# The first loads, spans and exponents of an item, begun in the last turns of the item before

## The chip, the core and the metric

One core of a Trainium2 chip runs the whole program. The metric is the device time in microseconds of one execution; lower is better. The engines are named as in the profile: PE (TensorE matmuls), PEld (its weight loads), DVE (VectorE), ACT (ScalarE), POOL (GpSimd), SP (SyncE, which issues most of the DMAs). A small q behind a name means the engine's sequencer: waits, register arithmetic and branches.

## The reference, cut to what matters

A normalised input of 8192 rows of 512 goes through a recurrent attention with 16 heads of 32, and through an FP8-rounded product beside it. The recurrence is what the phase of this study restructures:

```
def step(S, inp):
    qt, kt, vt, at, gft = inp
    bs1 = einsum('bhk,bhkv->bhv', kt, S)
    S1 = S + at[..., :, None] * bs1[..., None, :]
    S2 = exp(gft)[..., None] * S1
    bs2 = einsum('bhk,bhkv->bhv', kt, S2)
    S3 = S2 + at[..., :, None] * bs2[..., None, :] + kt[..., :, None] * vt[..., None, :]
    o = einsum('bhk,bhkv->bhv', qt, S3)
    return (S3, o)
```

The outputs are then interleaved with two rows of zeros each and only the last 8192 of the 24576 rows are kept, so `o` is needed for the last 2731 steps alone; the earlier steps only move the state.

## The kernel before

Four phases run one behind the other: `project` (twice), `chunks`, `chain_states` and `finish`. The change touches `chunks` alone. It cuts time into chunks of 16 steps, and makes for each chunk a linear map of the state. An **item** is 2048 steps of four heads, that is 128 chunks; there are 16 items (0 to 15). An item has eight **pieces** of 256 steps, and one pass through the eight is the item's eight **turns** (p = 0 to 7).

Three stages of three neighbouring items run in the same turns: `make` of item i, `solve` (the triangular inverse) of item i-1, `out` of item i-2. In a turn p:

- SP loads a piece of the scratch tensor into one of three buffers `src` (`load`, L786), stores what `make` made (`out_right`, L793 to L801), brings it back two items later (`load_left`, L810 to L813, which also brings the inverse `c_tt`; `load_decay`, L821) and stores the maps (`out_maps`, L828). SP works down a list in order, and each entry first waits for a semaphore.
- DVE runs `front(i, p+1)` (two subtractions, `c_dm` at L1012 and `c_he` at L1013, that give the spans of the next piece), then `back(i, p)` (L1045 to L1072: products, then three transposes), then a share of the solve's rounds (L770, L772), then `read_q` (items 8 to 15) and `finish_maps` (L1088, L1091) of the piece before.
- ACT runs `exponents(p+1)` (four exponentials and a copy, L922 to L926) between reading PE's results (`read_y`, `read_products`, `read_maps`).
- PE waits for the left rows of `back` (L1056), then runs `products`, `y_products` (L1185) and `map_products`.
- POOL makes one diagonal per piece, `c_gi` (L906).

At an item's end PE transposes the solved lanes (L1234), ACT copies eight banks of them (`c_ttr`, L975), DVE writes eight banks of the next triangles (`c_tl`, L1148), ACT four more (L984). At an item's start, ahead of the eight turns, SP issues `load(i, 0)` and `load(i, 1)`, DVE runs `front(i, 0)` and then, as the first work of turn 0, `front(i, 1)`, and ACT runs `exponents(0)`; only then can `back(i, 0)` begin.

Every engine runs the same list of items through `run` and `turns`: items 0 and 1 are written out, items 2 to 7 are a loop (loop 1), 8 and 9 another (loop 2, with the queries), 10 to 15 a third (loop 3, with the queries in the outputs too), and the two items of the drain are written out. The loops' branch is at L742. A buffer of `src` is freed by `back` of the last piece that lay in it: pieces 0, 3 and 6 share one, 1, 4 and 7 another, 2 and 5 the third.

Of the kernel before, what the change touches and what calls it, by code (L numbers as in the profile page):

```python
# [28 lines left out]
NP = QT // PT  # L29
# [617 lines left out]
def chunks(nc, sems, ctx, consts, scratch):  # L647
# [83 lines left out]

        return i * (NP // 2) + p // 2

    def turns(body):

        for i in range(2):
            body(i, False, True, i > 0, False, False)
        return [(2, NOQ, False, False), (NOQ, NOQ + 2, True, False), (NOQ + 2, ITEMS, True, True)]

    def run(eng, body):  # L740
        for a, b, has_q, out_q in turns(body):
            with eng.Fori(a, b) as i:  # L742
                body(i, has_q, True, True, True, out_q)
        body(ITEMS, True, False, True, True, True)
        body(ITEMS + 1, True, False, False, True, True)

    def loads(i, p):

# [30 lines left out]
    with nc.Block() as block:  # L779
        @block.sync  # L780
        def _(sp):
# [46 lines left out]
                sp.dma_start(dst_t[:, :, p * PU:(p + 1) * PU, :].rearrange("a p u x -> p (a u x)"),  # L828
                             mb[:, p % 2, 0:PU * (MBQ if out_q else MBN)]).then_inc(store2[p % 2], 16)

            def body(i, has_q, make, solve, out, out_q):
                if make:
                    load(i, 0, has_q)
                    load(i, 1, has_q)
                if out:
                    sp.wait_ge(tt_ready, i - 2 + 1 + 1)
                    settle(sp, passed_sp)
                    for b in range(2):
                        sp.wait_ge(store1[b], (i - 2 + 1) * (NP // 2 * 48) + 1)
                        settle(sp, passed_sp)  # L840
                    load_left(i - 2, 0)
                    load_decay(i - 2, 0, out_q)
                    load_decay(i - 2, 1, out_q)
                for p in range(NP):
                    if make:
                        if p + 2 < NP:
                            load(i, p + 2, has_q)
                        if p:
                            out_right(i, p - 1, has_q)
                    if out:  # L850
                        if p + 1 < NP:
                            load_left(i - 2, p + 1)
                        if p:
                            out_maps(i - 2, p - 1, out_q)
                            if p + 1 < NP:
                                load_decay(i - 2, p + 1, out_q)
                if make:
                    out_right(i, NP - 1, has_q)
                if out:
                    out_maps(i - 2, NP - 1, out_q)  # L860
# [7 lines left out]
        @block.gpsimd  # L868
        def _(pool):
            n = [0]  # L870

            def link(ins):
                n[0] += 1
                ins.then_inc(pool_setup, 1)
                pool.wait_ge(pool_setup, n[0] + 1)

            for t in (lqx, rr[1], vm, tl, rec, qg):
                link(pool.memset(t[:], 0.0))
            for t in (lmask, qmask, cmask):
                link(pool.memset(t[:], 1.0))  # L880
            link(pool.memset(eye[:], 0.0))
            link(pool.affine_select(out=tl[:], in_=tl[:], compare_op=ALU.not_equal, fill=1.0, base=0,
                                    pattern=[[0, HG], [1, MI], [-1, MI]], channel_multiplier=0))
            link(pool.affine_select(out=lmask[:], in_=lmask[:], compare_op=ALU.is_gt, fill=0.0, base=0,
                                    pattern=[[1, CH], [-1, CH]], channel_multiplier=0))
            for h in range(HG):
                r = slice(h * HD, (h + 1) * HD)

                link(pool.affine_select(out=eye[r], in_=eye[r], compare_op=ALU.not_equal, fill=1.0, base=0,
                                        pattern=[[-1, HD]], channel_multiplier=1))  # L890
                link(pool.affine_select(out=qmask[r], in_=qmask[r], compare_op=ALU.is_ge, fill=0.0, base=1,
                                        pattern=[[2, CH]], channel_multiplier=-1))

                link(pool.affine_select(out=qmask[r, SUB:CH], in_=qmask[r, SUB:CH], compare_op=ALU.is_ge, fill=0.0,
                                        base=-CH, pattern=[[0, SUB]], channel_multiplier=1))
                link(pool.affine_select(out=cmask[r], in_=cmask[r], compare_op=ALU.is_ge, fill=0.0,
                                        base=CH - 1, pattern=[[0, SUB]], channel_multiplier=-1))
            pool.sem_inc(setup, 1)

            def body(i, has_q, make, solve, out, out_q):  # L900
                for p in range(NP):
                    if out:
                        jo = (i - 2) * NP + p
                        pool.wait_ge(qg_in[p % 2], (pair(i - 2, p) + 1) * 16 + 1)
                        pool.wait_ge(mb_ready, jo + 1)
                        pool.tensor_tensor(gi[:, p % 2], eye[:].unsqueeze(1).to_broadcast([P, PU, HD]),  # L906
                                           qg2[:, p % 2, 0:PU].unsqueeze(2).to_broadcast([P, PU, HD]), ALU.mult)\
                            .then_inc(gi_ready, 1)

            run(pool, body)  # L910

        @block.scalar
        def _(act):
            def body(i, has_q, make, solve, out, out_q):
                yw = RWQ if out_q else HD

                def exponents(p):
                    j = i * NP + p
                    b = p % 2
                    act.wait_ge(span_ready, j + 1 + 1)  # L920
                    act.wait_ge(rows_ready, j + 1)
                    act.activation(en[:], dm[:, b], ACT.Exp, scale=-1.0)  # L922
                    act.activation(dm[:, b], dm[:, b], ACT.Exp)
                    act.activation(ff[:], src[:, p % NB, GO:QO], ACT.Exp)
                    act.activation(he[:, b], he[:, b], ACT.Exp).then_inc(exps, 1)
                    act.activation(vm[:, :, 1], src[:, p % NB, VO:GO], ACT.Copy).then_inc(vm_ready, 1)  # L926
# [26 lines left out]
                        act.activation(mbv(b, False)[:, us], psM[half][:].rearrange("p (u x) -> p u x", x=2 * HD), ACT.Copy)\  # L953
                           .then_inc(m_read, 1)

                if make:
                    exponents(0)
                for p in range(NP):
                    if out:
                        read_y(p, 0)  # L960
# [2 lines left out]
                    if out:  # L963
                        read_y(p, 1)
                    if make and p + 1 < NP:
                        exponents(p + 1)
                    if out:
                        read_maps(p, 0)
                        read_maps(p, 1)
# [23 lines left out]
        def _(dve):  # L993
# [116 lines left out]
                dve.copy_predicated(out=recv[:, :, HD + SUB:RWQ], data=qcs[:, b],  # L1110
                                    mask=cmask[:].bitcast(U32).unsqueeze(1).to_broadcast([P, PU, SUB])).then_inc(aq_free, 1)

            def body(i, has_q, make, solve, out, out_q):
                if make:
                    front(i, 0)
                ch = Chain(dve, dve_solve, i - 1, SOLVE_STEPS) if solve else None
                for p in range(NP):
                    if make:
                        if p + 1 < NP:
                            front(i, p + 1)  # L1120
                        back(i, p, has_q)
                    if solve:
                        if p == 0:
# [31 lines left out]
        def _(pe):  # L1155
            heads = [slice(h * HD, (h + 1) * HD) for h in range(HG)]

            def body(i, has_q, make, solve, out, out_q):
                yw = RWQ if out_q else HD

                if solve or out:
# [562 lines left out]
```

## Time and profile before

| | us |
|---|---|
| median of 3 runs (lowest, highest) | 4631.01 (4629.02, 4631.1) |
| the profiled execution, its own time | 4640.81 |
| its span, first to last instruction | 4639.1 |
| phase `chunks` in the span, DVE's first to last use of `c_src` and `c_tl` | about 1159 to 3520, with the drain to 3720 |
| busy in the whole span: PE, DVE, ACT, POOL | 2977.7, 2860.3, 1470.0, 779.3 |

The span leaves out 1.7 us of the execution's own time. Times in the rows count from the span's start. The chain of work that ended last, as the profile gives it, reaches back only through the last phase, so the rows below are taken from `chunks` directly.

### The profile page before, as it was taken

The page shows a single profiled execution, that of the slowest core. Times are in us where ns is not written, and L with a number is a line of the kernel's source. Part 1 is how long each engine was busy: PE and PEld are TensorE (multiplying, and loading weights), DVE is VectorE, ACT ScalarE, POOL GpSimd, SP SyncE. Part 2 cuts the span into 40 slices and gives each one's busy share as a digit, 9 for nine tenths or more (in the row PEclk, how much of TensorE's full clock was granted, in tenths as well). Part 3 has the DMA queues.
Part 4 walks back from the last instruction along what each step waited for, and adds up shares of the span by engine and source line. Part 5 has one row for each costly group of instructions (what it writes and reads, how often), then busy time and mean ns, then how long its engine had stood idle before and what let it go on. Part 6 is the DMA issues. An engine that isn't in the chain of part 4 may idle for free. (4 is left out here: it accounts for less than half of the span.)

```text
span 4639.1 us, 261841 instructions
## 1 busy us (share of the span) xinstructions
PE 2977.7 (64%) x116308; PEld 2218.0 (48%) x116324; DVE 2860.3 (62%) x6063; ACT 1470.0 (32%) x2639; POOL 779.3 (17%) x392
## 2 busy tenths in 40 slices
PE   5999499995436555555555566656566667667454
PEld 2434144442435555555554556555556555566222
DVE  4555334432778877779888877887887044445333
ACT  3666245552223233222332333333332200000342
POOL 3666246545000000000000000000000000000000
PEclk9999699997556667666776777777777755567677
DMA  2333223322426555555554655655555544566221
GB/s 77 126 118 102 99 83 121 120 84 101 145 83 204 171 189 172 176 179 178 186 179 165 210 187 193 218 171 193 198 188 182 177 135 136 187 189 208 77 82 47
DMA packets 410457, 700.24 MB, mean 151 GB/s; under 512 B 55908, under 2 KB 267792, under 8 KB 410193
## 3 DMA queue, kind: packets, MB, share of 16 engines
q1 hardware_dynamic: 393045, 685.83, 44.7%
q10 hardware_dynamic: 17148, 11.37, 0.8%
q8 instruction: 107, 1.75, 0.2%
q14 instruction: 157, 1.29, 0.1%
HBM read 338.63 MB, written 324.88 MB: 143 GB/s over the span
## 5 line engine op out<-in xcount | busy, mean ns | idle before, releaser
L1174 PE MATMUL c_psD<-c_lqx,c_rr 32*32 32x32 f32 (+1 forms) x16384 | 492.9, 244 | 979.7 <-DVEq L1056 963.9
L1174 PEld LDWEIGHTS c_psD<-c_lqx,c_rr 32*32 32x32 f32 x16384 | 456.1, 145 | 993.8 <-issue 993.8
L906 POOL TENSOR_TENSOR c_gi<-c_eye,c_qg 128x512 f32<-128x512 f32 x128 | 158.3, 1241 | 2398.9 <-DMA c_qg<-qg_scr 2398.9
L1174 PE MATMUL c_psC<-c_lqx,c_r 32*32 32x16 f32 (+1 forms) x16384 | 482.6, 213 | 5.0 <-issue 5.0
L1174 PEld LDWEIGHTS c_psC<-c_lqx,c_r 32*32 32x32 f32 x16384 | 469.2, 150 | 5.8 <-issue 5.4
L941 ACT ACTIVATE c_ysb<-c_psY 128x256 f32<-128x256 f32 (+1 forms) x256 | 113.9, 445 | 1124.1 <-PE c_psY L1185 1122.5
L770 DVE TENSOR_TENSOR c_tmp<-c_tl 128x120 f32<-128x120 f32 (+14 forms) x480 | 426.5, 889 | 56.7 <-DVE c_rec L1072 42.2
L772 DVE TENSOR_TENSOR c_tl<-c_tl,c_tmp 128x120 f32<-128x120 f32 (+14 forms) x480 | 430.6, 897 | 16.6
L1185 PE MATMUL c_psY<-c_rc,c_tt 32*32 32x32 f32 (+1 forms) x16384 | 292.6, 238 | 84.6 <-DMA c_rc<-rec_scr 60.8
L1185 PEld LDWEIGHTS c_psY<-c_rc,c_tt 32*32 32x32 f32 x16384 | 261.4, 141 | 103.8 <-issue 94.9
L1205 PE MATMUL c_psB<-c_ld,c_ysb 32*32 32x32 f32 x8192 | 281.5, 205 | 24.9 <-issue 24.9
L1198 PE MATMUL c_psM<-c_ysb,c_ld 32*32 32x48 f32 x8192 | 282.3, 220 | 15.6 <-issue 12.3
L1207 PE MATMUL c_psB<-c_ld,c_ysb 32*16 32x32 f32 x8192 | 279.7, 199 | 0.0
L1205 PEld LDWEIGHTS c_psB<-c_ld,c_ysb 32*32 32x32 f32 x8192 | 261.2, 112 | 16.3 <-issue 16.3
L1207 PEld LDWEIGHTS c_psB<-c_ld,c_ysb 32*16 32x16 f32 x8192 | 244.8, 101 | 11.0 <-issue 11.0
L1198 PEld LDWEIGHTS c_psM<-c_ysb,c_ld 32*32 32x32 f32 x8192 | 235.2, 116 | 24.8 <-issue 21.4
L1407 PE MATMUL s_psP<-s_S,s_m 32*32 32x32 f32 x8192 | 175.9, 238 | 81.4 <-DVE s_S L1361 43.8
L1407 PE MATMUL s_psP<-s_S,s_mo 32*32 32x32 f32 x8192 | 159.7, 227 | 95.6 <-DMA s_mo<-mq_scr 75.4
L1526 ACT ACT_TABLE_LOAD x22 | 28.2, 1283 | 583.6 <-PEq L93 580.6
L1407 PEld LDWEIGHTS s_psP<-s_S,s_m 32*32 32x32 f32 x8192 | 147.3, 143 | 109.9 <-issue 107.9
L1361 DVE TENSOR_TENSOR s_S<-s_m,s_psP 128x64 f32<-128x64 f32 x512 | 112.1, 221 | 135.5 <-PE s_psP L1407 130.3
L1201 PE MATMUL c_psM<-c_ysb,c_ld 32*32 32x32 f32 x8192 | 184.6, 207 | 8.1 <-issue 3.2
(292 smaller groups left out, 7026.3 us busy)
## 6 DMA issues: line engine op xcount, KB each, us to landing
lv_scr<-c_lv SPq DMA_DIRECT2D x128, 512.0 KB, 4.7
c_ld<-lv_scr SPq DMA_DIRECT2D x256, 256.0 KB, 2.9
mq_scr<-c_mb SPq DMA_DIRECT2D x64, 896.0 KB, 5.3
s_mo<-mq_scr SPq DMA_DIRECT2D x64, 896.0 KB
rec_scr<-c_rec SPq DMA_DIRECT2D x128, 384.0 KB, 3.2
c_rc<-rec_scr SPq DMA_DIRECT2D x256, 192.0 KB, 2.9
c_src<-src_scr SPq DMA_DIRECT2D x64, 656.0 KB, 6.9
c_src<-src_scr SPq DMA_DIRECT2D x64, 528.0 KB, 4.5
```

Source lines behind the costliest of these rows:

```text
L770: ch.link(eng.tensor_tensor(t, col, row, ALU.mult))
L772: ch.link(eng.tensor_tensor(acc, acc, t, ALU.add))
L906: pool.tensor_tensor(gi[:, p % 2], eye[:].unsqueeze(1).to_broadcast([P, PU, HD]), qg2[:, p % 2, 0:PU].unsqueeze(2).to_broadcast([P, PU, HD ...
L941: act.activation(ysb[:, half, 0:RB * yw], psY[:, 0:RB * yw], ACT.Copy).then_inc(y_read, 1)
L1174: last = nc.tensor.matmul(ps[r, o:o + n], rr[k][r, u], lqx[r, u, x:x + n], start=True, stop=True)
L1185: last = nc.tensor.matmul(psY[r, u * yw:(u + 1) * yw], tt[r, half, u], rc2[r, half, u * RWQ:u * RWQ + yw], start=True, stop=True)
L1198: nc.tensor.matmul(psM[half][r, y:y + RWQ], l[r, 0:HD], ysb[r, half, y:y + RWQ], start=True, stop=True)
L1201: nc.tensor.matmul(psM[half][r, 2 * y:2 * y + HD], l[r, 0:HD], ysb[r, half, y:y + HD], start=True, stop=True)
L1205: nc.tensor.matmul(psB[half][r, u * 2 * HD:u * 2 * HD + HD], ysb[r, half, y:y + HD], l[r, HD:2 * HD], start=True, stop=True)
L1207: last = nc.tensor.matmul(psB[half][h * HD:h * HD + CH, u * 2 * HD + HD:(u + 1) * 2 * HD], ysb[r, half, y + HD:y + RWQ], l[r, HD:2 * HD], ...
L1361: dve.tensor_tensor(S[:, b, gs], tile[:, par, gs, c * w + b0:c * w + b0 + HD], psP[f][:, 0:NF * HD].rearrange("p (g v) -> p g v", v=HD), A ...
L1407: last = nc.tensor.matmul(psP[f][r, (g % NF) * HD:(g % NF + 1) * HD], tile[r, par, g, c * w:c * w + HD], S[r, a, g], start=True, stop=True)
```

## The change

`run` no longer takes its stretches from `turns`: items 7 and 15 are now written out as well, each behind a loop that ends one item earlier. Each body gets `next_q`, which says whether a next item is made and whether it has queries. In turn 6 SP issues `load(i+1, 0)` and in turn 7 `load(i+1, 1)`, ahead of that turn's `out_right`. In turn 7 DVE runs `front(i+1, 0)` ahead of `back(i, 7)`, and ACT runs `exponents(i+1, 0)` between `read_y(7, 1)` and `read_maps(7, 0)`. At the start of an item they are gone, but for item 0. `src`'s buffers, the semaphores and the arithmetic stay as they were. Of the diff, the places where only the list of arguments of `body` changes (POOL, PE and the other engines) are left out.

```
@@ run
-    def turns(body):
-
-        for i in range(2):
-            body(i, False, True, i > 0, False, False)
-        return [(2, NOQ, False, False), (NOQ, NOQ + 2, True, False), (NOQ + 2, ITEMS, True, True)]
-
     def run(eng, body):
-        for a, b, has_q, out_q in turns(body):
-            with eng.Fori(a, b) as i:
-                body(i, has_q, True, True, True, out_q)
-        body(ITEMS, True, False, True, True, True)
-        body(ITEMS + 1, True, False, False, True, True)
+
+        body(0, False, True, False, False, False, False)
+        body(1, False, True, True, False, False, False)
+        with eng.Fori(2, NOQ - 1) as i:
+            body(i, False, True, True, True, False, False)
+        body(NOQ - 1, False, True, True, True, False, True)
+        with eng.Fori(NOQ, NOQ + 2) as i:
+            body(i, True, True, True, True, False, True)
+        with eng.Fori(NOQ + 2, ITEMS - 1) as i:
+            body(i, True, True, True, True, True, True)
+        body(ITEMS - 1, True, True, True, True, True, None)
+        body(ITEMS, True, False, True, True, True, None)
+        body(ITEMS + 1, True, False, False, True, True, None)
@@ sync
-            def body(i, has_q, make, solve, out, out_q):
-                if make:
-                    load(i, 0, has_q)
-                    load(i, 1, has_q)
+            def body(i, has_q, make, solve, out, out_q, next_q):
+                if isinstance(i, int) and i == 0:
+                    load(0, 0, has_q)
+                    load(0, 1, has_q)
...
                         if p + 2 < NP:
                             load(i, p + 2, has_q)
+                        elif next_q is not None:
+                            load(i + 1, p + 2 - NP, next_q)
                         if p:
                             out_right(i, p - 1, has_q)
@@ scalar
-                if make:
-                    exponents(0)
+                if isinstance(i, int) and i == 0:
+                    exponents(0, 0)
...
                     if make and p + 1 < NP:
-                        exponents(p + 1)
+                        exponents(i, p + 1)
+                    elif next_q is not None:
+                        exponents(i + 1, 0)
@@ vector
-                if make:
-                    front(i, 0)
+                if isinstance(i, int) and i == 0:
+                    front(0, 0)
...
                         if p + 1 < NP:
                             front(i, p + 1)
+                        elif next_q is not None:
+                            front(i + 1, 0)
                         back(i, p, has_q)
```

## Rows read from the trace of the kernel before

**Rows 1.** Stretches, items 2,4,7,8,9,12: length; busy PE, PEld, DVE, ACT, POOL; clock, DMA.

```profile
1360.57:1513.30 152.73, 85.07 (x5207) 80.31 (x5206) 116.53 (x222) 44.77 (x104) 11.29 (x10) 0.66 0.53 175
1654.85:1797.34 142.49, 80.61 (x5200) 76.53 (x5200) 114.86 (x221) 43.44 (x100) 8.68 (x8) 0.68 0.54 179
2081.34:2216.27 134.93, 80.41 (x5195) 76.69 (x5196) 114.46 (x221) 42.23 (x96) 6.79 (x6) 0.67 0.55 184
2216.27:2373.28 157.01, 83.35 (x5207) 77.73 (x5206) 130.22 (x269) 46.84 (x120) 11.81 (x8) 0.71 0.53 176
2373.28:2521.26 147.98, 77.86 (x5195) 72.91 (x5196) 130.10 (x268) 44.15 (x112) 10.75 (x8) 0.72 0.56 184
2852.39:3018.64 166.25, 100.93 (x6224) 95.50 (x6224) 133.62 (x276) 54.19 (x132) 10.00 (x8) 0.72 0.56 192
```

**Rows 2.** Waits, 1300 to 3700: us in total, times, longest.

```profile
PE c_psD L1174 <- DVEq L1056: 830.7, 107, 12.1
...
DVE c_tl L1148 <- ACT c_ttr L975: 99.8, 15, 8.6
...
DVE c_dm L1012 <- issue: 64.6, 11, 7.6
```

**Rows 3.** Timeline of DVE (start, length), items 6 to 7, jump back.

```profile
2072.61 1.14 DVE L1148 COPY_PREDICATED c_tl<-c_lmask,c_psD 128x64 f32<-128x64 uint32 x8
...
2081.34 0.46 DVE L1012 TENSOR_TENSOR c_dm<-c_src 128x288 f32<-128x288 f32 x1 [7.59 <-issue]
...
2083.81 0.69 DVE L1045 TENSOR_TENSOR c_rr<-c_src,c_en 128x512 f32<-128x512 f32 x1 [0.58 <-ACT c_he L925]
```

**Rows 4.** L742 on DVE, 2072 to 2078: ns, first and last start.

```profile
L742 DVEq FUSED_REGOPS  x1: 85/85/85, 2077.8 to 2077.8; - x1
```

**Rows 5.** Timeline of DVE, items 7 to 8, no jump.

```profile
2215.22 1.14 DVE L1148 COPY_PREDICATED c_tl<-c_lmask,c_psD 128x64 f32<-128x64 uint32 x8
...
2216.27 0.45 DVE L1012 TENSOR_TENSOR c_dm<-c_src 128x288 f32<-128x288 f32 x1
...
2219.56 1.42 DVE L1045 TENSOR_TENSOR c_rr<-c_src,c_en 128x512 f32<-128x512 f32 x1 [1.41 <-ACT c_he L925]
...
2235.90 0.69 DVE L1045 TENSOR_TENSOR c_rr<-c_src,c_en 128x512 f32<-128x512 f32 x1 [3.85 <-ACT c_he L925]
```

**Rows 6.** Timeline of DVE, item 12, behind a jump back.

```profile
2852.39 0.46 DVE L1012 TENSOR_TENSOR c_dm<-c_src 128x288 f32<-128x288 f32 x1 [4.54 <-issue]
...
2853.45 1.31 DVE L1012 TENSOR_TENSOR c_dm<-c_src 128x288 f32<-128x288 f32 x1 [0.23 <-DVE c_he L1013]
...
2871.23 0.69 DVE L1045 TENSOR_TENSOR c_rr<-c_src,c_en 128x512 f32<-128x512 f32 x1 [4.04 <-ACT c_he L925]
...
2889.99 0.46 DVE L1012 TENSOR_TENSOR c_dm<-c_src 128x288 f32<-128x288 f32 x1 [3.41 <-DMA c_src<-src_scr]
...
2891.11 0.69 DVE L1045 TENSOR_TENSOR c_rr<-c_src,c_en 128x512 f32<-128x512 f32 x1 [0.29 <-DVE c_he L1013]
```

**Rows 7.** Groups of ACT, chunks: busy us, mean ns of one.

```profile
L922 ACT ACTIVATE c_en<-c_dm 128x288 f32<-128x288 f32 x128 | 57.9, 453 | 112.7 <-DVEq L1014 111.6 <-ACT c_tl L984 1.1
```

**Rows 8.** Timeline of POOL, start of item 7.

```profile
2078.89 2.05 POOL L906 TENSOR_TENSOR c_gi<-c_eye,c_qg 128x512 f32<-128x512 f32 x2 [24.12 <-DMA c_qg<-qg_scr]
```

**Rows 9.** Timeline of POOL, start of item 12.

```profile
2853.40 2.27 POOL L906 TENSOR_TENSOR c_gi<-c_eye,c_qg 128x512 f32<-128x512 f32 x2 [21.56 <-DMA c_qg<-qg_scr]
```

**Rows 10.** The page's part 6: KB each, median us to landing.

```profile
c_src<-src_scr SPq DMA_DIRECT2D x64, 528.0 KB, 4.5
```

**Rows 11.** Timeline of DVE, item 6, turns 6 and 7.

```profile
2040.82 0.67 DVE L1072 STREAM_TRANSPOSE c_rec<-c_re 128x512 f32<-128x512 f32 x1
...
2049.54 0.68 DVE L1045 TENSOR_TENSOR c_rr<-c_src,c_en 128x512 f32<-128x512 f32 x1
```

**Rows 12.** Timeline of SP, the same turns.

```profile
2045.07 0.47 SPq L810 DMA_DIRECT2D c_tt<-c_ttr  x1
```

**Rows 13.** Timeline of PE, the same turns.

```profile
2054.20 0.43 PE L1185 MATMUL c_psY<-c_rc,c_tt 32*32 32x32 f32 x14
```

More of the change, by code:

```diff
@@ L898, in _, with body @@
             pool.sem_inc(setup, 1)
-            def body(i, has_q, make, solve, out, out_q):
+            def body(i, has_q, make, solve, out, out_q, next_q):
                 for p in range(NP):
@@ L913, in _, with body, exponents @@
         def _(act):
-            def body(i, has_q, make, solve, out, out_q):
+            def body(i, has_q, make, solve, out, out_q, next_q):
                 yw = RWQ if out_q else HD
-                def exponents(p):
+                def exponents(i, p):
                     j = i * NP + p
@@ L1111, in read_q, with body @@
                                     mask=cmask[:].bitcast(U32).unsqueeze(1).to_broadcast([P, PU, SUB])).then_inc(aq_free, 1)
-            def body(i, has_q, make, solve, out, out_q):
-                if make:
-                    front(i, 0)
+            def body(i, has_q, make, solve, out, out_q, next_q):
+                if isinstance(i, int) and i == 0:
+                    front(0, 0)
                 ch = Chain(dve, dve_solve, i - 1, SOLVE_STEPS) if solve else None
@@ L1156, in _, with body @@
             heads = [slice(h * HD, (h + 1) * HD) for h in range(HG)]
-            def body(i, has_q, make, solve, out, out_q):
+            def body(i, has_q, make, solve, out, out_q, next_q):
                 yw = RWQ if out_q else HD
```

## The prediction

> **What bounds the kernel now.** I read the stretches of single items first, cut from one item's first span to the next one's, then the waits of the phase, then DVE's timeline over two item boundaries, and last the queues that the change moves work past.
>
> The profiled execution took 4640.81 us, 1.7 more than its span; `chunks` is half of it. There DVE is the engine that sets the pace: it is busy 114 to 134 us of each item's 135 to 166 [rows 1], and PE's largest wait by far is for the left rows that DVE makes, 830.7 us in 107 waits [rows 2]. So what counts is DVE's own idle time, and two places hold most of it, both at an item's end: the wait for ACT's copies of the solved lanes, 99.8 us in 15 times, and an idle time in front of the first span of an item that the profile calls "issue", 64.6 us in 11 times [rows 2]. The first the change leaves alone. The second I look at closely.
>
> At the boundary of items 6 and 7 DVE's last triangle write ends at 2073.75 (2072.61 + 1.14), and the first span starts at 2081.34 [rows 3]. Between them DVE's sequencer shows its first instruction behind the loop's branch at 2077.8 [rows 4]. For the whole of it the profile names nothing that DVE waited for; it is the jump back that costs. At the boundary of items 7 and 8, where loop 1 ends and the code runs straight on, the same step costs nothing: the write ends at 2216.36, the span starts at 2216.27 [rows 5]. Item 7, whose end is straight, is 134.93 us, item 4, with a jump, 142.49: the difference of 7.56 is the stall of 7.59 [rows 1, 3]. The three loops have 5, 1 and 5 jumps, which are the 11 waits. In loop 3 a jump costs less, 4.54 us [rows 6].
>
> **The change, part by part.** Its words are about work begun early; its loops are cut shorter too. I cost both.
>
> *The moved front.* Behind a jump DVE now runs two fronts and waits 0.58 us for ACT before `back` begins: 2081.34 to 2083.81, 2.47 us [rows 3]. With one front it is 1.12, the distance from a regular turn's front to its `back`, 2889.99 to 2891.11 [rows 6]. That saves 1.35 us at the head. But the front is not gone; it stands in turn 7 ahead of `back(i, 7)`, for 1.12 and some 0.23 of waiting ahead of it [rows 6], again 1.35. There PE waits for that very `back`, and everything to the item's end follows PE. So at a jump, the move by itself is worth 0, with 0.3 either way.
>
> *ACT's exponents* are five operations of at most 0.45 us [rows 7], 2.3 together, and now stand ahead of `read_maps(7, 0)`. ACT is busy 43 to 54 us of an item [rows 1], and I cost them at nothing: the time that it waits for PE's maps covers them. Without that cover they would add up to 2.3 us in each of 15 items.
>
> *Straight starts* (items 2, 8, 10). The head is 3.20 us now, 2216.36 to 2219.56 [rows 5], since ACT finishes its own end of the item first. It becomes 1.12 less an overlap of 0.09, that is 1.03. Saved 2.17, paid 1.35 in turn 7: 0.8 each, together -2.5.
>
> *Two jumps fewer.* Items 7 and 15 are written out, so the jumps 6 to 7 and 14 to 15 go: -7.59 and, by loop 3's, -4.54 [rows 3, 6], together -12.1.
>
> *Item 7 as code that runs for the first time.* What starts straight into new code is slower on PE: item 2 is 10.2 us longer than item 4 (152.73 and 142.49), and item 8 is 9.0 longer than item 9, of which 4.5 is the jump at its end, leaving 4.5 [rows 1, 6]. In item 8 it shows as 3.85 us in which DVE's second `back` waits for ACT, behind PE [rows 5]. Item 7 was reached by a jump to code already run; now it pays between 4.5 and 10.2. I take +6, nearer to item 8, since it enters like it from the end of loop 1. Item 15 pays nothing more: items of loop 3 show the same late start even behind a jump, 4.04 and 3.41 us [rows 6].
>
> By the Trainium skill (Runtime: NRT & Kernel Launch, "Instruction fetch mechanics") an engine's sequencer fetches its code ahead in sequence, and a taken branch to a target outside its window must wait for a fetch. The rows of jumps and straight boundaries agree [rows 3, 5]. By the page alone, every jump less is gain and written-out code is free; that would be -12.1 without the +6. The rows of items 2 and 8 say otherwise [rows 1], and they decide.
>
> *The second wait in loop 1.* Its stall is in two parts: 2077.8 is the branch itself, and from there another 3.5 us pass until 2081.34, with two sequencer instructions between [rows 3, 4]. Loop 3's whole stall is 4.54 [rows 6]. The two instructions belong to the front that the change takes from the loop's head, and all later code shifts. I expect loop 1's four remaining jumps to cost what loop 3's cost: 3.05 less each, -12.2. Bounds: 0, if the second wait stays, and this.
> Against it: POOL's pair of `c_gi`, 2078.89 to 2080.94, lies inside the stall today [rows 8]. In item 12, where the pair runs beside DVE from 2853.40 [rows 9], a span of 0.46 takes 1.31 [rows 6], so two operations lose 0.85 each. With a shorter stall loop 1 gets this collision: 0 to 1.7 per jump, I take 1.2, +4.8. Sum of the step: -7.4.
>
> *Loads.* In turns 6 and 7 they are hidden where a solve lies between: the load needs `back(i, 6)` done, 2041.49, lands 4.5 us after issue [rows 10], and DVE begins turn 7 with `back` at 2049.54 [rows 11]. In item 0 there is no solve and the front waits for it: 0 to 4.5, I take +1. Loop 2's jump and loop 3's four: 0.
>
> Sum: -2.5 - 12.1 + 6 - 7.4 + 1 = -15.0 us. The profiled execution would go from 4640.8 to 4625.8; against the median of 4631.0 that is 4616.
>
> **Rivals.**
>
> *R1, the layout gives nothing.* The second wait of loop 1 stays: -15.0 + 7.4 = -7.6, 4623; with item 7 as dear as item 2, -3.4, 4628. For it: why that wait sits where it does no row tells. Against: two of three loops lack it.
>
> *R2, slower: SP is held up.* In turn 6 SP now stands at `load(i+1, 0)` until `back(i, 6)` is done, a whole turn later than any other load waits, and `out_right(i, 5)` and `load_left(i-2, 7)` stand behind it. It is free at 2041.5; the load and three stores at some 0.6 us each bring it to 2043.9, and `load_left` started at 2045.07 anyway [rows 11, 12]. Its data is wanted by `y_products` at 2054.20 [rows 13], some 4 to 5 us after it lands. It decides once queue and order together delay the landing by 6 us or more: 2 us in each of 14 items would be +28, 4645. For it: the 528 KB piece [rows 10] and the stores are queued ahead of that load. Against: the margin above.
>
> *R3, much faster: PE stops fetching in loop 3.* Each start there loses 4.04 us of DVE at its second `back` and 3.41 at the span of turn 2 [rows 6]. If shifted code let PE keep the loop, as loop 2 seems to in item 9, four items would gain about 7 each: -28 more, 4588. An item of loop 3 runs 6224 matmuls; without 80 transposes that is 768 a turn and as many weight loads, with the transposes some 1700 instructions that the loop holds [rows 1]; loop 2, with 5196, holds some 1440. For it: the loop is only a fifth larger than one that keeps its code. Against: nothing aims at it. The same section of the Trainium skill gives PE a window of 2048 instructions. By that page loop 3 should fit already; its late starts speak against it.
>
> **How the numbers follow.** My forecast 0.56, R1 0.26, R2 0.12, R3 0.06. The likeliest is 4616; its own range is 4606 (first run 4.5, no collision, 1 us gained at each jump of loop 3) to 4620 (first run 10.2). The range of 4605 to 4631 takes in R1, with item 0 at its dear end, and leaves out R2 and R3, 0.18 together. A measurement of this kernel can tell about 0.2%, 9.3 us, from no change. Faster than that: 0.50 of my 0.56, R3 and a little of R1, 0.57. Within: the rest of mine and most of R1, 0.30. Slower: R2 and a little of R1, 0.13.
>
> **What would show it.** The "issue" wait before the first span, which moves to `front(i, 1)`: 9 times, none at items 7 and 15, about 4.5 us in loop 1 (right) or 7 (R1). Item 7's stretch some 6 us longer in its first two turns, with ACT behind PE named. `back(i, 7)` 1.35 us later within its turn. `c_tt`'s load of turn 7 still near 3.6 us behind `back(i, 6)`'s end (wrong if PE then waits for `c_rc` in turn 7: R2). The forecast fails above all if item 7's first run costs over 12 us, or if loops 2 or 3 get the second wait: 5 times 3.05.

## The result, and the profile after

| | before | after |
|---|---|---|
| median of 4 runs (lowest to highest), us | 4630.02 (4620.0 to 4631.1) | 4577.34 (4566.03 to 4583.19) |
| profiled execution, its span | 4640.81, 4639.1 | 4581.59, 4579.9 |
| end of the last triangle write of `chunks` in the span | 3509.2 | 3451.6 |

The ratio is 0.9888 with a 95% interval of 0.9863 to 0.9913: the change saves 52.7 us at the medians. The prediction was 4616, range 4605 to 4631; the sign was right, the size was not. In the profiles 57.6 of the 59.2 us are gained inside `chunks`. The profiled execution of the kernel before lies 10.8 us above its median, that of the changed kernel 4.25, so the difference of the profiles is larger than that of the medians.

The waits of the changed kernel, 1300 to 3700 (us in total, times, longest), answer to [rows 2]:

```profile
PE c_psD L1182 <- DVEq L1062: 794.9, 108, 12.1
...
DVE c_tl L1156 <- ACT c_ttr L981: 94.6, 15, 8.6
...
DVE c_dm L1018 <- issue: 25.9, 9, 3.4
DVE c_rr L1051 <- ACT c_he L929: 25.1, 14, 5.3
DVE c_dm L1018 <- DMA c_src<-src_scr: 17.5, 6, 4.4
```

The wait in front of an item's first span came 9 times, as foretold, but it is 25.9 us, not 9 times 4.5: each jump that is left costs less than loop 3's did before. These are DVE's timelines of the changed kernel at the straight boundary of items 6 and 7 and at loop 3's jump into item 12:

```profile
2058.81 1.14 DVE L1156 COPY_PREDICATED c_tl<-c_lmask,c_psD 128x64 f32<-128x64 uint32 x8
2059.86 0.45 DVE L1018 TENSOR_TENSOR c_dm<-c_src 128x288 f32<-128x288 f32 x1
...
2060.90 0.69 DVE L1051 TENSOR_TENSOR c_rr<-c_src,c_en 128x512 f32<-128x512 f32 x1 [0.22 <-DVE c_he L1019]
...
2811.41 1.14 DVE L1156 COPY_PREDICATED c_tl<-c_lmask,c_psD 128x64 f32<-128x64 uint32 x8
2814.79 0.46 DVE L1018 TENSOR_TENSOR c_dm<-c_src 128x288 f32<-128x288 f32 x1 [2.23 <-issue]
...
2815.91 0.69 DVE L1051 TENSOR_TENSOR c_rr<-c_src,c_en 128x512 f32<-128x512 f32 x1 [0.29 <-DVE c_he L1019]
```

The straight boundary is what was expected: no stall, and 1.04 us from the span to `back`. The jump took 2.23 us where [rows 6] had 4.54. Items 2, 4, 7, 8, 9, 11 and 12 as stretches, from first span to first span, in the columns of [rows 1]:

```profile
1361.46:1508.05 146.59, 82.77 (x5207) 77.65 (x5206) 117.27 (x222) 44.66 (x104) 9.48 (x8) 0.71 0.55 179
1646.43:1784.95 138.52, 79.69 (x5200) 75.53 (x5200) 115.88 (x220) 43.24 (x100) 9.04 (x8) 0.69 0.57 184
2059.86:2196.05 136.19, 81.59 (x5203) 76.86 (x5202) 116.81 (x222) 43.20 (x100) 9.30 (x8) 0.70 0.58 189
2196.05:2348.82 152.77, 83.73 (x5207) 78.29 (x5206) 129.69 (x270) 46.42 (x120) 11.07 (x8) 0.72 0.57 184
2348.82:2496.90 148.08, 78.42 (x5195) 73.77 (x5196) 130.20 (x268) 43.80 (x112) 11.47 (x8) 0.72 0.56 183
2658.37:2814.79 156.42, 93.49 (x6224) 88.71 (x6224) 133.50 (x277) 53.67 (x132) 10.55 (x8) 0.78 0.60 203
2814.79:2979.26 164.47, 99.09 (x6224) 93.62 (x6224) 133.56 (x276) 53.92 (x132) 10.03 (x8) 0.75 0.59 196
```

Two things came otherwise than in the sum. Item 7, now run for the first time as code of its own, is 1.3 us longer than in [rows 1], not 6. And items 11 and 12 are the same loop, behind a jump each, but 8 us apart. What differs is PE's code fetch. The DMA view lists two queues of kind "instruction": q8 moves packets of 16 KB, q14 of 8 KB (on the page of this run, part 3: 93 packets with 1.52 MB and 167 with 1.37). From one jump to the next, items 11 (2655 to 2812) and 12 (2812 to 2975) of the changed kernel (packets, MB, share of 16 engines):

```profile
q14 instruction: 11, 0.09, 0.2%
...
q8 instruction: 9, 0.15, 0.4%
q14 instruction: 11, 0.09, 0.2%
```

In item 11 q8 moves nothing; in item 12 it moves nine blocks, as it did before in each of items 11 to 14. Items 11 and 13 are without (156.4 and 156.8 us), 12 and 14 with (164.5, and 158.7 with a straight end). Lengths of items here and below are from first span to first span.

The third thing stands in the DMA view around a jump of loop 3: DMA busy in 40 slices (tenths), and us from issue to landing. The kernel before, 2840 to 2855:

```profile
DMA  9998998996999998999999999999999898642410
...
c_src<-src_scr SPq DMA_DIRECT2D x3, 656.0 KB, 6.3
...
c_tt<-c_ttr SPq DMA_DIRECT2D x2, 128.0 KB, 4.7
```

The changed kernel, 2805 to 2817:

```profile
DMA  9999999995000000192788989998897693365211
...
c_src<-src_scr SPq DMA_DIRECT2D x1, 656.0 KB, 4.9
...
c_tt<-c_ttr SPq DMA_DIRECT2D x2, 128.0 KB, 2.0
```

DVE ends its triangle writes 7.8 us behind the left edge in the first and 7.6 in the second. Before, SP had issued the item's two first pieces at 2840.7 to 2842.4, and whatever came next stood behind 1.3 MB: `c_tt`, a small transfer, needed 4.7 us. Now the pieces have landed in the item before, the engines stand empty for nearly two us, and `c_tt` needs 2.0; what keeps them busy again at the jump are SP's smaller loads. Code comes over DMA engines too, as the two instruction queues show. That gave a theory, **Q**: a jump's stall holds the time that its code waits behind data. Its rival was **P**: the place of the code alone sets the stall.

### The profile page after: what moved, and what is told of

The parts are those of the page before. It is cut to its first block and busy times, and to the rows that moved or that the text cites. A ratio compares the mean times of both kernels' runs of the same rounds, so it can differ in the third digit from the quotient of the medians.

```text
span 4579.9 us, 261096 instructions
## 1 busy us (share of the span) xinstructions
PE 2957.2 (65%) x116324; PEld 2198.1 (48%) x116324; DVE 2867.2 (63%) x6063; ACT 1465.6 (32%) x2639; POOL 780.7 (17%) x392
## 3 DMA queue, kind: packets, MB, share of 16 engines
q8 instruction: 93, 1.52, 0.1%
q14 instruction: 167, 1.37, 0.1%
## 5 line engine op out<-in xcount | busy, mean ns | idle before, releaser
L1182 PEld LDWEIGHTS c_psC<-c_lqx,c_r 32*32 32x32 f32 x16384 | 463.8, 149 | 10.4 <-issue 9.9
L774 DVE TENSOR_TENSOR c_tl<-c_tl,c_tmp 128x120 f32<-128x120 f32 (+14 forms) x480 | 432.2, 901 | 16.6
L1193 PE MATMUL c_psY<-c_rc,c_tt 32*32 32x32 f32 (+1 forms) x16384 | 289.1, 236 | 85.5 <-DMA c_rc<-rec_scr 55.5
L1206 PE MATMUL c_psM<-c_ysb,c_ld 32*32 32x48 f32 x8192 | 275.1, 217 | 15.7 <-issue 12.3
L1415 PEld LDWEIGHTS s_psP<-s_S,s_mo 32*32 32x32 f32 x8192 | 135.8, 135 | 117.5 <-issue 114.8
```

What stands on the lines that cost most here:

```text
L774: ch.link(eng.tensor_tensor(acc, acc, t, ALU.add))
L1182: last = nc.tensor.matmul(ps[r, o:o + n], rr[k][r, u], lqx[r, u, x:x + n], start=True, stop=True)
L1193: last = nc.tensor.matmul(psY[r, u * yw:(u + 1) * yw], tt[r, half, u], rc2[r, half, u * RWQ:u * RWQ + yw], start=True, stop=True)
L1206: nc.tensor.matmul(psM[half][r, y:y + RWQ], l[r, 0:HD], ysb[r, half, y:y + RWQ], start=True, stop=True)
L1415: last = nc.tensor.matmul(psP[f][r, (g % NF) * HD:(g % NF + 1) * HD], tile[r, par, g, c * w:c * w + HD], S[r, a, g], start=True, stop=True)
```

## The experiments

For each run the mean stall at a jump is read as [rows 3, 6] are, from the end of the last triangle write to the first span. "Fetching" lists which of items 11 to 14 have 8 or more blocks on q8. Runs of one group shared a chip and a median of the kernel before; ratios are to it.

| run | us, median | ratio, 95% interval | stall, loop 1 | loops 2, 3 | fetching | chunks' end |
|---|---|---|---|---|---|---|
| (before) | 4630.0 | 1 | 7.22 | 4.75 | all | 3509.2 |
| (changed) | 4577.3 | 0.9888, 0.9863 to 0.9913 | 3.09 | 2.71 | 12, 14 | 3451.6 |
| before_dvepad | 4617.2 | 0.9964, 0.9950 to 0.9977 | 3.29 | 4.40 | all | 3487.4 |
| cuts_only | 4611.0 | 0.9954, 0.9941 to 0.9968 | 6.79 | 3.94 | 11, 14 | 3479.4 |
| loads_cuts | 4603.6 | 0.9941, 0.9927 to 0.9954 | 6.16 | 2.99 | none | 3457.0 |
| loads_twice | 4591.1 | 0.9911, 0.9897 to 0.9924 | 3.63 | 4.58 | 11 | 3454.9 |
| before_pepad | 4600.9 | 0.9950, 0.9936 to 0.9963 | 7.22 | 4.75 | none | 3463.5 |
| after_pepad | 4568.7 | 0.9875, 0.9859 to 0.9890 | 2.90 | 2.74 | none | 3432.7 |
| fronts_start | 4582.0 | 0.9904, 0.9889 to 0.9919 | 2.99 | 2.75 | none | 3444.7 |
| dve_written | 4515.6 | 0.9763, 0.9749 to 0.9776 | none | none | none | 3378.7 |
| cuts_pads | 4594.1 | 0.9928, 0.9915 to 0.9942 | 3.18 | 4.57 | none | 3463.0 |
| fronts_start_2 | 4577.5 | 0.9889, 0.9874 to 0.9904 | 2.87 | 2.90 | none | 3447.5 |
| after_dvepad | 4607.0 | 0.9950, 0.9937 to 0.9964 | 5.97 | 2.85 | 11, 14 | 3475.3 |
| dve_act_written | 4514.5 | 0.9766, 0.9749 to 0.9784 | none | none | none | 3376.9 |

The four groups' medians of the kernel before: 4630.0 (changed), 4631.3 (before_dvepad to loads_twice), 4626.4 (before_pepad to dve_written), 4628.2 (the rest). Stalls, fetching and `chunks`' end come from one profiled execution of each run. That of loads_cuts is the run's fastest, 12.3 us below its median, and that of cuts_pads its slowest, 7.6 above.

**before_dvepad: the second wait of loop 1 by itself.** The kernel before, with four increments of a semaphore that nobody waits for.

```
+            for _ in range(4):
+                settle(dve, passed_dve)
             run(dve, body)
```

> The kernel before, and DVE executes four more semaphore increments ahead of item 0, so that all its code behind them lies four instructions further on, as loop 1's does in the changed kernel. This is the prediction's term of -12.2 by itself (the second wait between the branch and the first span in loop 1, 2.7 to 3.5 us at each of five jumps). If that wait hangs on the place of the code: loop 1's stalls fall from 6.8 to 7.6 to about 4.5, 13 us together, less up to 5 for the collision with POOL: 4617 to 4622 against 4630. Theory Q by itself, or a wait that is a property of the loop: no change, 4630 within 3.

DVE's timeline of this run at the jump into item 4:

```profile
1644.19 1.14 DVE L1148 COPY_PREDICATED c_tl<-c_lmask,c_psD 128x64 f32<-128x64 uint32 x8
1648.41 0.46 DVE L1012 TENSOR_TENSOR c_dm<-c_src 128x288 f32<-128x288 f32 x1 [3.07 <-issue]
```

The run is 14.1 us faster with four instructions more that do nothing. The place of loop 1's code sets its second wait: 7.22 falls to 3.29, 3.93 us at each jump, where the prediction had taken 3.05. Loops 2 and 3 hardly move (4.75 to 4.40). The trace shows what the second wait is. In the kernel before, a further block of q14 starts 5.0 to 5.7 us behind the triangle write's end at each jump of loop 1, and the first span begins 1.4 to 1.6 us behind that block's end. In this run the first span begins 2.8 to 3.8 us behind the write, and that block starts only then, at 4.8 to 5.3.

**after_dvepad: the same wait, put back.** The changed kernel with 124 such increments; 4 and 124 together are 128.

> The changed kernel, and DVE executes 124 more increments ahead of item 0, so that loop 1 of DVE begins at the place within its blocks where it began in the kernel before, two instructions ahead of a border. If the second wait hangs on that place: four jumps of loop 1 go from about 3.1 to about 6.3 us (6.2 in the run of loads_cuts), 10 to 13 us slower than the changed kernel, 4587 to 4592. If it was the loads or the spans at the loop's head: no change, 4577 within 5.

DVE's timeline at the jump into item 4:

```profile
1654.50 1.14 DVE L1156 COPY_PREDICATED c_tl<-c_lmask,c_psD 128x64 f32<-128x64 uint32 x8
1661.39 0.46 DVE L1018 TENSOR_TENSOR c_dm<-c_src 128x288 f32<-128x288 f32 x1 [5.75 <-issue]
```

The stall is back, 5.97 against 3.09, 11.5 us over four jumps, with the fronts and loads of the changed kernel in place. The median is 29.6 us above the changed kernel's, where 10 to 13 were expected. The increments themselves take time ahead of item 0: its first `back` starts at 1171.99, 11.4 later than in the changed kernel's profile. The remaining 7 us or so were not separated.

**cuts_only and loads_cuts: the loops cut, without and with the early loads.** Items 7 and 15 are written out in both; spans and exponents begin at the item's start. DVE's and PE's code is the same in both and lies in the same place.

```
-        for a, b, has_q, out_q in turns(body):
...
+        with eng.Fori(2, NOQ - 1) as i:
+            body(i, False, True, True, True, False)
+        body(NOQ - 1, False, True, True, True, False)
...
```

loads_cuts adds the changed kernel's loads in turns 6 and 7:

```
+                        elif next_q is not None:
+                            load(i + 1, p + 2 - NP, next_q)
```

> The kernel before with only the loops cut: items 7 and 15 written out, loads, spans and exponents begun at the item's start as before. The changed kernel's profile lost 57.6 us in chunks (end of the last triangle write 3509.2 to 3451.6), of which two jumps fewer are 12.5 and the nine jumps left are shorter by 2 to 4 us each, 26 together; PE refetched its code in loop 3 in only every other item, and the two items without it (11 and 13) are 8.7 and 8.8 shorter. Theory Q (a jump must wait for code that comes over the same 16 DMA engines as the two first pieces of c_src, which before were issued a few us ahead of DVE's jump): here the pieces are still issued there, so the nine jumps left keep 4.5 to 5.0 us (loops 2 and 3) and about 7 (loop 1); gain 12.5 less 2.5 for item 7's first run, 10 us, and with PE's spared refetches, which hang on where PE's code lies and PE's code is that of the changed kernel, up to 17 more: 4603 to 4621 against 4630. Rival P (the place of DVE's code alone sets the stall): loop 1's jumps keep 7 since its label has not moved, but loops 2 and 3, whose labels have moved as in the changed kernel, fall to about 2.5: 8 us more than under Q.

> The changed kernel with spans and exponents put back to the item's start: loops cut and the first two loads of an item issued in turns 6 and 7. DVE's and PE's code lies instruction for instruction where it lies in the run with the cuts alone; only SP's list differs. Theory Q (code fetch behind the loads): the nine jumps left fall to 2.2 to 3.4 us in loops 2 and 3, and by some 2 us in loop 1 (its second wait may stay, since its label lies where it did before): about 20 us below the run with the cuts alone, 4585 to 4600, and within 10 us of the changed kernel. Rival P (place of the code): nothing changes against the run with the cuts alone, within 3 us. Rival F (the gain comes from the spans and exponents begun early): also nothing, and the whole distance to the changed kernel stays.

The cuts alone give 20.3 us: two jumps less (7.59 and 4.94 in the profile before), item 7 3.2 us longer (134.93 to 138.14), and PE's fetches gone from items 12 and 13. The mean of 3.94 is below the 4.5 to 5.0 expected by Q: at items 11 and 13 the profile names `c_src` as what the first span waited for (3.43 and 3.56 us), so there the data came last and not the code; the other three stalls are 3.89 to 4.50. With the early loads the stalls of loops 2 and 3 go from 3.94 to 2.99, as Q says and P does not. But loop 1's go from 6.79 to 6.16 alone, where some 2 us were expected by Q, and the runs are 7.4 us apart and not about 20. Their intervals overlap, and PE's fetches, which differ between the runs, blur them. So the pair was repeated with those held still.

**cuts_pads and fronts_start_2: the early loads, with PE's fetches the same.** The two kernels above with 190 increments on PE and 4 on DVE ahead of item 0.

> The kernel before with the loops cut, and 190 increments on PE and 4 on DVE ahead of item 0; loads, spans and exponents begin at the item's start as before. Against the run of fronts_start, whose DVE and PE code is the same instruction for instruction in the same place, this is the early loads alone, now with PE fetching nothing in items 11 to 14 in either. Theory Q (code fetch behind the pieces): jumps in loops 2 and 3 take 4.3 to 4.7 us here and 2.5 to 3.0 there, in loop 1 half a us more here: 9 to 13 us slower than fronts_start. Rival P (place of the code alone): the same within 3 us.

> The same kernel as fronts_start once more, for the comparison on one chip: 4582 within 5 us, 9 to 13 below cuts_pads under theory Q.

16.6 us lie between them and the intervals are apart. DVE's timeline of cuts_pads at the jump into item 12, and the DMA view around it, 2818 to 2833:

```profile
2823.66 1.14 DVE L1150 COPY_PREDICATED c_tl<-c_lmask,c_psD 128x64 f32<-128x64 uint32 x8
2829.29 0.46 DVE L1014 TENSOR_TENSOR c_dm<-c_src 128x288 f32<-128x288 f32 x1 [4.48 <-issue]
```

```profile
c_src<-src_scr SPq DMA_DIRECT2D x3, 656.0 KB, 5.6
...
c_tt<-c_ttr SPq DMA_DIRECT2D x2, 128.0 KB, 4.8
```

The same two of fronts_start_2, whose stall there is its longest in loop 3; the DMA view from 2807 to 2822:

```profile
2812.95 1.14 DVE L1152 COPY_PREDICATED c_tl<-c_lmask,c_psD 128x64 f32<-128x64 uint32 x8
2817.66 0.46 DVE L1016 TENSOR_TENSOR c_dm<-c_src 128x288 f32<-128x288 f32 x1 [3.57 <-issue]
```

```profile
c_src<-src_scr SPq DMA_DIRECT2D x1, 656.0 KB, 4.7
...
c_tt<-c_ttr SPq DMA_DIRECT2D x2, 128.0 KB, 2.0
```

DVE's and PE's code is the same; what differs is the data on its way at the jump. In loops 2 and 3 the stall is 4.57 against 2.90, 8.4 us over five jumps; in loop 1, with its smaller pieces, 3.18 against 2.87, 1.2 over four. These 9.6 us are the stalls. The trace shows the code itself come later. At these five jumps the first block of 8 KB on q14 behind the triangle write starts, in the mean, 2.53 us behind the write's end in cuts_pads and 0.61 in fronts_start_2, and DVE's first instruction behind the branch follows that start by 1.8 to 1.9 us (2.4 at two of the ten jumps). At all five jumps of cuts_pads the first piece has landed 1.2 to 3.8 us before the first span, so DVE does not wait for the data there. The profiles' `chunks` differ by 15.5, of which 2.2 already stand at the end of item 0; the remaining 3.7, and what the median has beyond, were not separated.

**loads_twice: the traffic put back.** The changed kernel, and SP fetches the two first pieces of each item once more at its start, into a spare tile that nothing reads (`again`).

```
+                elif make:
+                    again(i, has_q)
```

> The changed kernel, and at each item's start (1 to 15) SP issues the item's first two pieces once more, into a spare tile that nothing reads, at the place in its list where the kernel before loaded them: 528 or 656 KB each. All else is the changed kernel's. Theory Q: the jumps' stalls go back to 4.5 to 5 us, 1.5 to 2.5 each at nine jumps: 14 to 23 us slower than the changed kernel, 4591 to 4600; c_tt's load at the item's start lands 4 to 5 us after its issue, not 2. Rival P: the stalls stay at 2.2 to 3.4 and the time at 4577, at most a few us more for other transfers that wait.

The DMA view of this run around the jump into item 12, 2810 to 2826:

```profile
DMA  9999999999860106958999999899999999997987
...
c_spare<-src_scr SPq DMA_DIRECT2D x2, 656.0 KB, 4.8
...
c_tt<-c_ttr SPq DMA_DIRECT2D x2, 128.0 KB, 4.8
```

Loops 2 and 3 go back to 4.58 us a jump (2.71 without), loop 1 only to 3.63 (3.09): 11.5 us in nine jumps. Here the pieces that DVE needs had come in the item before, so the stall is not a wait for them. The code's block starts 2.47 us behind the triangle write at the jumps of loops 2 and 3, 0.61 in the changed kernel. The run is 13.7 slower at the medians, 0.23% by the ratios, whose intervals overlap, and its `chunks` ends only 3.3 later, with PE fetching in one item less; the stalls carry the verdict. Q holds for loops 2 and 3. In loop 1 most of the fall is P's.

**after_pepad and before_pepad: PE's code moved.** The changed kernel with 190 increments on PE, and the kernel before with 117.

```
+            for _ in range(190):
+                settle(pe, passed_pe)
             pe.wait_ge(setup, 2 + 1)
             run(pe, body)
```

> The changed kernel, and PE executes 190 more semaphore increments ahead of item 0, while it has nothing else to do, so that all its code behind them lies 190 instructions further on. In the profiles so far, with PE's code of loop 3 in one and the same place, PE fetched that code anew (9 blocks of 16 KB in an item) in 2 of 4 items behind a jump in the changed kernel, in 2 of 4 with the cuts alone, in 1 and in none in the two other runs, and in 4 of 4 in the kernel before, where it lies elsewhere; items with it take 161 to 165 us, without 154 to 159. Theory L (whether loop 3 fits into what PE keeps hangs on where its code begins, and in the changed kernel it sits on the edge): 190 instructions on, it fits wholly: no fetches in items 11 to 14, 156 us each, 9 us less in items 12 and 4 in 14: about 14 below the changed kernel, 4560 to 4567, and a narrower spread of its runs. Rival: the fetches hang on the times of the jumps and not on the place; 0 to 2 items still fetch, 4570 to 4580.

> The kernel before, and PE executes 117 more semaphore increments ahead of item 0; its loop 3 then begins at the same place within its blocks as in the run of the changed kernel with 190. Theory L: items 11 to 15, which now fetch 8 or 9 blocks each, fetch none, and DVE's late second back (3.4 to 4.0 us) and its late span of turn 2 (3 to 3.4) go: 6 to 8 us in each of five items, 30 to 40 together: 4590 to 4600 against 4630. This was the prediction's rival R3, there at 28 for four items. Rival: no change.

The instruction queues from 2500 to 3480, of the kernel before and of before_pepad:

```profile
q8 instruction: 51, 0.84, 0.4%
q14 instruction: 39, 0.32, 0.1%
...
q14 instruction: 40, 0.33, 0.1%
q8 instruction: 11, 0.18, 0.1%
```

And of the changed kernel and after_pepad:

```profile
q8 instruction: 35, 0.57, 0.2%
q14 instruction: 60, 0.49, 0.2%
...
q14 instruction: 59, 0.48, 0.2%
q8 instruction: 16, 0.26, 0.1%
```

Items 11 to 14 fetch nothing in either. The increments were PE's alone, and q8 alone reacts (51 to 11, q14 39 to 40), so q8 is PE's. DVE's waits of the kernel before and of before_pepad, 1300 to 3700, show where the gain lies:

```profile
DVE c_rr L1045 <- ACT c_he L925: 42.7, 23, 6.4
DVE c_dm L1012 <- DMA c_src<-src_scr: 18.1, 6, 3.8
...
DVE c_dm L1012 <- issue: 64.6, 11, 7.7
DVE c_rr L1045 <- ACT c_he L925: 22.0, 23, 3.6
DVE c_dm L1012 <- DMA c_src<-src_scr: 4.1, 3, 3.0
```

The jumps are untouched, 64.6 us as in [rows 2]; the late `back` is 22.0 us (42.7 before) and the late `c_src` 4.1 (18.1 before). Items 11 to 15 are 5.7, 7.6, 6.1, 6.4 and 6.7 us shorter, and the run 25.4, less than the 30 to 40 expected. In the changed kernel the same shift brings items 12 and 14 to 157.0 and 153.8 (164.5 and 158.7). Its median is 8.6 lower than the changed kernel's (14 were expected), its `chunks` 18.9: the phases behind it, whose PE code is shifted too, take 7 us longer (1135.5 against 1128.3), and the reason was not looked for. The four runs now lie within 2.9 us, where the changed kernel's spread over 17. PE itself changes too: in item 12 it is busy for 92.74 us at a mean granted clock of 0.78, against 99.09 at 0.75 in the changed kernel (both are means between the clock's two levels; the rows stand below and above). How much of a fetch's price is the wait for code and how much the slower matmuls was not separated.

**fronts_start: the early spans and exponents by themselves.** after_pepad with these two put back to the item's start, the exponents on ACT in the same way, and 4 increments on DVE.

```
-                if isinstance(i, int) and i == 0:
-                    front(0, 0)
+                if make:
+                    front(i, 0)
```

> The changed kernel with spans and exponents put back to the item's start (loads stay early, loops stay cut), and with 190 increments on PE and 4 on DVE ahead of item 0, so that PE's code lies as in the run of the changed kernel with 190, and DVE's loop 1 begins where it begins in the changed kernel. Against that run this is the moved spans and exponents alone. The prediction has 0 for them at a jump and -0.8 at each of three straight starts, -2.5, and +1 in item 0, so this would be 1 to 4 us slower than the changed kernel with 190. Rival (the early spans are worth their 1.35 us at every item's head and are free in turn 7): 14 to 20 us slower.

The run is 13.3 us slower: far more than the prediction's 1 to 4, nearly the rival's 14 to 20, but in other places than the rival had it. The nine items behind a jump are the same within 1.4 us each, 1.1 longer in sum. The six with a straight start are longer here: 0.5 in item 1, 3.6 in 2, 2.2 in 7, 3.1 in 8, 3.0 in 10 and 3.4 in 15, 15.8 together. Item 0 is 3.8 shorter (2.9 in the repeat, fronts_start_2).

**dve_written and dve_act_written: no jumps at all.** after_pepad with DVE's 16 items written out, then ACT's too.

```
-            run(dve, body)
+            for i in range(ITEMS + 2):
+                has_q, out = i >= NOQ, i >= 2
+                body(i, has_q, i < ITEMS, 1 <= i <= ITEMS, out, i >= NOQ + 2,
+                     (i + 1 >= NOQ) if i < ITEMS - 1 else None)
```

> The changed kernel with 190 increments on PE, and on DVE alone all 16 items written out, with no loop; the other engines keep their loops. If a jump on DVE is what costs (2.2 to 3.4 us at each of nine jumps, 26 in the changed kernel's profile) and written-out code costs DVE nothing where it runs straight on: 26 less than the changed kernel with 190, and up to 4 more from POOL's collisions at the items' starts: 4535 to 4545. Rival (DVE's code, twice as long, stalls at its own fetches, or PE's and ACT's jumps are late next): the gain is under 10.

> The run of dve_written, and ACT's 16 items written out too. If ACT's jumps and its register work are on no path (it waits 90 to 98 us of an item for PE): the same within 4 us, 4515. If its jump at the item's end is late next: 1 to 3 us less in each of 12 items, 4480 to 4503.

Items 4 and 12 of after_pepad, from `back` to `back`:

```profile
1644.18:1781.84 137.66, 80.45 (x5200) 76.32 (x5200) 115.24 (x221) 43.21 (x100) 9.02 (x9) 0.70 0.57 185
2811.00:2967.99 156.99, 92.74 (x6224) 87.91 (x6224) 133.22 (x276) 53.69 (x132) 9.41 (x8) 0.78 0.60 202
```

And of dve_written:

```profile
1630.42:1763.72 133.30, 79.96 (x5200) 75.81 (x5200) 115.42 (x220) 43.20 (x102) 9.25 (x8) 0.73 0.58 191
2769.19:2921.12 151.93, 94.67 (x6224) 89.99 (x6224) 133.03 (x277) 53.70 (x134) 10.17 (x8) 0.78 0.61 208
```

The run is 53.1 us faster, twice what was expected. DVE's busy time in these items is the same, so what is gained is idle time. The nine stalls are 25.3 of it. The rest is in small gaps: in item 4 the wait ahead of `finish_maps` is 1.35 us in 7 times instead of 2.46, that ahead of `back` 0.22 each instead of 0.29. Written out, DVE waits for constants and needs no register arithmetic ahead of a wait; that this is the reason is argued from the gaps, not tested. ACT's loop cost nothing: 4514.5, 0.9766 against 0.9763.

By the Trainium skill (Runtime: NRT & Kernel Launch, "Instruction fetch mechanics") a taken branch out of its window costs a fetch, and kernels do well to be written out; for DVE the runs agree, with 25.3 us of stalls gone. The same section of the Trainium skill calls the crossing into a next block mostly hidden. For PE the runs differ: an item that fetches its nine blocks anew is 5.7 to 7.6 us longer (before against before_pepad), and there the measurement decides.

## Why the prediction was wrong, point by point

The steps of its sum, with what each measured. They come from different runs and are not quite additive.

| step | predicted | measured | where |
|---|---|---|---|
| front moved, at jumps | 0 | -1.1 | fronts_start, nine items |
| straight starts | -2.5 (three) | -15.8 (six; -9.7 for those three) | fronts_start |
| two jumps fewer | -12.1 | -12.5 | stalls before |
| item 7 runs for the first time | +6 | +3.2 | cuts_only |
| second wait of loop 1, with POOL's collision | -7.4 | -11.3 (four fifths of 14.1) | before_dvepad |
| item 0 | +1 | +3.8 | fronts_start |
| loop 2's jump and loop 3's four | 0 | -9.6 by the stalls of all nine jumps, up to -16.6 | cuts_pads |
| PE's fetches in loop 3 | not in the sum | -12.9 (two items at 6.5) | before_pepad |
| sum | -15.0 | -56 to -63 | (profiles: -57.6 in `chunks`) |

**The step that failed** is "Loop 2's jump and loop 3's four: 0", and with it the part on the loads. In cuts_pads against fronts_start_2 those five jumps fell by 8.4 us together, and all nine by 9.6. The prediction asked of the loads only whether they hold up SP and whether their data comes in time. Both answers were right: `c_tt`'s load of turn 7 starts 3.2 to 3.8 us behind `back(i, 6)` in items 2 to 7, as before, and at no jump of the changed kernel does the first span wait for `c_src`. What was not asked is what stood behind the loads at their old place: the code that DVE needs at its jump.

**The straight starts failed too,** and by as much: -2.5 was predicted, and it was -15.8. Only items 2, 8 and 10 were counted, though items 7 and 15 now start straight as well. And the head was priced alone: DVE's second `back` also waits less (in items 2, 8 and 10 1.40, 0.53 and 4.80 us in after_pepad against 2.83, 3.28 and 6.69 in fronts_start).

**R3 was half right and weighed too low.** Its mechanism is the one measured, and its place: the late second `back` and the late span of turn 2. In the changed kernel it came in two items of four, worth 12.9 us where the sum had nothing. It was given 0.06 because "nothing aims at it"; but the change moved PE's code, and whether a moved loop fits is a matter of its place, not of aim.

**Terms mis-sized, mechanism right.** The second wait was 3.93 us a jump and not 3.05, since it was sized by loop 3's stall, which itself held the data's share (4.75, of which Q takes 1.7). That the shift freed loop 1 of it was luck: the prediction had no row that tells which place is free of it. POOL's collision came as priced: behind each of the four jumps of loop 1 in the changed kernel two operations of DVE beside `c_gi` are longer, by 1.3 us together (for instance 1.16 for 0.69 and 1.26 for 0.42), where 1.2 was taken. Four times 3.93 less 1.3 is 10.4, near the 11.3 read from the medians. Item 7's first run cost 3.2 with the cuts alone, under its lower bound of 4.5, and 1.3 in the changed kernel, where the early front helps it too. In item 0 the front in turn 7 waits 4.44 us for its piece in the changed kernel, at the dear end of the 0 to 4.5 given.

**Right:** the early front is worth nothing at a jump, since it is paid in turn 7 (1.11 us later there in items 2 to 6, predicted 1.35); two jumps fewer; R1 fell with before_dvepad; R2 did not come (PE's wait for `c_rc` is 55.5 us after, 56.2 before; its price of 4645 is 4644 by its own terms).

**Open:** PE's code of loop 3 lies in the same place in the changed kernel, cuts_only, loads_cuts, loads_twice and after_dvepad, and fetched in 2, 2, 0, 1 and 2 of items 11 to 14. The place decides whether it can fit (all or none in the padded and the old place); what decides at the edge was not found.

## What to carry to other kernels

A change that adds or takes a few instructions moves all code behind it: price the place of each loop before the edit itself, and test it with idle instructions ahead of the loop (4 on DVE gave 14.1 us here, 117 on PE 25.4). Ask of each large transfer what code is fetched while it is queued. Where one engine sets the pace, try its loop written out, for that engine alone: the version with DVE written out and PE's loop shifted took 4515.6 us, 110.8 below the kernel before and 53.1 below the changed one with the same shift, and writing out ACT as well gave no more.

## What the runs showed of the hardware that was not expected

- Code fetch is slowed by data on its way: the same jump takes 2.90 us where `c_tt` lands in 2.0, and 4.57 where 1.3 MB more is queued and it lands in 4.7 (means of five jumps, fronts_start_2 and cuts_pads); the code's block starts 0.61 and 2.53 us behind the triangle write.
- DVE's second wait behind a jump comes and goes with the code's place: gone 4 instructions on, back 128 on, at 3 to 4 us (before_dvepad, after_dvepad). It is the wait for one more block of 8 KB.
- PE's loop 3, where it is fetched anew in nine blocks of 16 KB, costs 5.7 to 7.6 us an item (before against before_pepad). In the kernel before the nine blocks start from 5 us before to 29 us behind the item's first span, and their price shows on DVE, one engine further, as a late `back`.
